# Eight DRAM copies of the M and decay rows, and three buffers for their transfers

**Profile.** One profiled execution on the slowest core, in us unless ns is written; L12 is line 12 of the kernel. 1 busy time (PEld: TensorE's weight loads), 2 busy tenths in 40 slices (PEclk: granted clock), 3 DMA queues, 4 the chain that ended last, 5 costly groups with the idle time before them and its releaser, 6 DMA issues. The chain is left out here.

```text
span 1866.5 us, 33538 instructions
## 1 busy us (share of the span) xinstructions
PE 1644.2 (88%) x10234; PEld 1303.6 (70%) x10251; DVE 1268.9 (68%) x2848; ACT 945.9 (51%) x2069; POOL 907.7 (49%) x1044
## 2 busy tenths in 40 slices
PE   5576829999969999999999999999999939999990
PEld 3376827777747778777777777777777727888870
DVE  5556866666657787887878888887888763443435
ACT  2243436666646666666666666666666622222210
POOL 2022334444336665676775766767667551222220
PEclk9687669999989999999999999999999968999995
DMA  6365224444452222222331322313322052222218
GB/s 235 87 136 104 56 93 156 164 146 161 154 169 79 75 86 74 73 80 87 97 97 52 97 86 83 97 54 105 93 82 74 24 161 64 72 68 69 72 56 273
DMA packets 115904, 190.83 MB, mean 102 GB/s; under 512 B 13312, under 2 KB 57472, under 8 KB 113472
## 3 DMA queue, kind: packets, MB, share of 16 engines
q1 hardware_dynamic: 104496, 167.29, 29.4%
q0 software_dynamic: 6480, 17.74, 2.6%
q10 hardware_dynamic: 4800, 4.20, 0.7%
HBM read 130.22 MB, written 58.89 MB: 101 GB/s over the span
## 5 line engine op out<-in xcount | busy, mean ns | idle before, releaser
L1871 POOL TENSOR_SCALAR xnT<-xnT,at_inverse_sums 128x512 f32<-128x512 f32 x512 | 346.8, 691 | 297.2 <-DVE at_inverse_sums L1738 296.3
L1522 PE MATMUL at_turned<-ident,xnT 128*128 128x128 f32 x2048 | 272.8, 274 | 2.5 <-POOL xnT L1871 1.9
L1522 PEld LDWEIGHTS at_turned<-ident,xnT 128*128 128x128 f32 x2048 | 236.3, 140 | 51.2 <-POOL xnT L1871 18.5
L1669 ACT ACTIVATE xnT<-at_scores_b,at_neg_max 128x512 f32<-128x512 f32 x256 | 176.6, 690 | 184.2 <-DVE at_neg_max L1744 182.5
L1744 DVE TENSOR_REDUCE at_neg_max<-at_scores_b 128x1 f32<-128x512 f32 x256 | 175.1, 684 | 20.7 <-PE at_scores_b L1514 18.8
L1669 ACT ACTIVATE xnT<-at_scores_a,at_neg_max 128x512 f32<-128x512 f32 x256 | 175.4, 685 | 0.1
L1744 DVE TENSOR_REDUCE at_neg_max<-at_scores_a 128x1 f32<-128x512 f32 x256 | 174.4, 681 | 0.2 <-PE at_scores_a L1514 0.2
L2387 POOL DMA_INDIRECT expert_result<-ex_y,ex_result_numbers x71 | 67.8, 955 | 216.5 <-DVE ex_result_numbers L2493 163.5
L1885 POOL TENSOR_TENSOR at_k_lo_twice<-at_k_raw,at_k_hi_twice 128x512 fp32r<-128x512 f32 x128 | 161.0, 1280 | 3.0 <-POOL rt_rows L2110 2.3
L2468 ACT ACTIVATE ex_hidden<-ex_h_psum 128x512 f32<-128x512 f32 x71 | 42.4, 597 | 206.1 <-PE ex_h_psum L2418 206.1
L1545 PE MATMUL at_out<-at_w,at_o_T 128*128 128x256 f32 x512 | 134.5, 385 | 8.3 <-DVE x_res L1759 7.6
(11 more groups left out here) (305 smaller groups left out, 3820.4 us busy)
## 6 DMA issues: line engine op xcount, KB each, us to landing
at_k_raw<-k_rows SPq DMA_DIRECT2D x256, 128.0 KB
v_rows<-bn_v_out SPq DMA_DIRECT2D x32, 512.0 KB, 2.8
k_rows<-bn_k_out SPq DMA_DIRECT2D x32, 512.0 KB, 2.9
at_w_q<-wq_halves SPq DMA_DIRECT2D x64, 256.0 KB, 2.9
at_v<-v_rows SPq DMA_DIRECT2D x16, 1024.0 KB, 5.0
ex_rows<-expert_in SPq DMA_DIRECT2D x72, 128.5 KB, 2.1
gate_raw_weights<-M_rows SPq DMA_DIRECT2D x16, 512.0 KB, 6.4
x_res<-in_x SPq DMA_DIRECT2D x8, 512.0 KB, 5.1
```

The source lines that it names most:

```text
L1522: last = pe.transpose(tp[hd][:, j, :], pr[:, m, hd, j * P:(j + 1) * P], k.ident[:])
L1669: act.activation(pr[:, m, hd, :], bank[:], ACT.Exp, bias=nmax[:, m, hd:hd + 1], accum_out=sums[:, m, hd:hd + 1]).then_inc(exped, 1)
L1871: pool.tensor_scalar(pr[:, m, hd, :], pr[:, m, hd, :], rinv[:, m, hd:hd + 1], 1.0, ALU.mult, ALU.mult).then_inc(normed, 1)
```

**Timings so far.**

- time, median of 3 runs: 1867.33 us (1865.33 to 1870.69)
- the profiled execution's own time, and its span: 1868.19 us, span 1866.5 us
- mLSTM units, first M load issued to last unit's product: about 80.4 to 233 us
- TensorE busy in the whole span: 1644.2 us (88%)
- VectorE busy: 1268.9 us (68%)
- M loads (16), issue to landing, lowest / median / highest: 4.7 / 6.6 / 18.8 us
- decay loads (32), issue to landing, lowest / median / highest: 2.7 / 7.3 / 10.1 us
- VectorE idle before `q_decayed`, ended by a decay load: 43.5 us in 9 waits
- GpSimd idle before the mask, ended by an M load: 103.4 us in 14 waits

**Task.**

```python
def _mlstm_parallel_stabilized(q, k, v, igate_preact, fgate_preact):
    log_fg = jax.nn.log_sigmoid(fgate_preact)
    cs = ...cumsum(log_fg)...
    log_D = where(causal, cs[t] - cs[s], -inf) + igate_preact[s]
    max_log_D = jnp.max(log_D, axis=-1, keepdims=True)
    D = jnp.exp(log_D - max_log_D)
    qk = jnp.einsum('bhsd,bhtd->bhst', q, k) / jnp.sqrt(dh)
    C = qk * D
    normalizer = jnp.maximum(jnp.abs(jnp.sum(C, axis=-1, keepdims=True)), jnp.exp(-max_log_D))
    return jnp.einsum('bhst,bhtd->bhsd', C / (normalizer + EPS_BACKEND), v)

x = x + tanh(g_xattn[0]) * _L0_xattn_ref(_layernorm(x), ctx, ctx, ...)    # the mLSTM
x = x + tanh(g_ffn[0])   * _L0_ffn_ref(_layernorm(x), ...)                # ternary FFN
x = x + tanh(g_xattn[1]) * _L1_xattn_ref(_layernorm(x), ctx, ...)         # 16-head attention
x = x + tanh(g_ffn[1])   * _L1_ffn_ref(_layernorm(x), ...)                # 8 experts, top 2
```

**Patch.** Both DRAM tensors hold each row eight times; partitions 16i to 16i + 15 read copy i of M, and 8i to 8i + 7 of each half read copy i of decay. The two heads of a unit lie next to each other in DRAM, so M is read in pieces of 4 KB in place of 2 KB. M and decay have three buffers each, and three units' rows are loaded before the first context rows; the first loads alternate between M and decay. Some semaphores of later stages are shared, to keep within their number.

```diff
+COPIES = 8
...
-        m_d = nc.dram_tensor("M_rows", (H0, B, S), F32, kind="Internal").ap()
-        f_d = nc.dram_tensor("decay_rows", (H0, B, S), F32, kind="Internal").ap()
+        m_d = nc.dram_tensor("M_rows", (COPIES, H0 // HP, B, HP, S), F32, kind="Internal").ap()
+        f_d = nc.dram_tensor("decay_rows", (COPIES, H0 // HP, B, HP, S), F32, kind="Internal").ap()
...
-        mb = gi.space[:, 0, :].rearrange("p (u r s) -> p u r s", u=2, r=2)
+        NM = 3
+        mb = [gi.space[:, 0, 2 * S * u:2 * S * (u + 1)].rearrange("p (r s) -> p r s", r=2) for u in range(2)]
+        mb.append(sb("M_third", [P, 2, S])[:])
...
-        fb = sb("decay", [P, 2, S])
+        fb = sb("decay", [P, NM, S])
...
                 def load_m(n):
-                    b, c, u = n // HP, n % HP, n % 2
-                    src = m_d[HP * c:HP * c + 2, b:b + 1, :].rearrange("r a s -> a r s").broadcast_to([P, 2, S])
-                    sp.dma_start(mb[:, u, :, :], src).then_inc(m_in[u], 16)
+                    b, c, u = n // HP, n % HP, n % NM
+                    src = m_d[:, c, b, :, :].rearrange("i r s -> i (r s)").unsqueeze(1).broadcast_to([COPIES, P // COPIES, 2 * S])
+                    sp.dma_start(mb[u].rearrange("p r s -> p (r s)"), src).then_inc(m_in[u], 16)
 
                 def load_f(n):
-                    b, c, u = n // HP, n % HP, n % 2
+                    b, c, u = n // HP, n % HP, n % NM
                     for r in range(2):
-                        sp.dma_start(fb[HD * r:HD * (r + 1), u, :],
-                                     f_d[HP * c + r, b:b + 1, :].broadcast_to([HD, S])).then_inc(f_in[u], 16)
+                        src = f_d[:, c, b, r, :].unsqueeze(1).broadcast_to([COPIES, HD // COPIES, S])
+                        sp.dma_start(fb[HD * r:HD * (r + 1), u, :], src).then_inc(f_in[u], 16)
 
                 for n in range(2):
                     load_m(n)
-                for n in range(2):
                     load_f(n)
+                load_m(2)
+                load_f(2)
                 sp.wait_ge(kw_done, 1)
                 load_kn(sp, 2)
                 for n in range(2, NU):
...
-                    sp.wait_ge(d_exp, n - 1)
-                    load_m(n)
-                    sp.wait_ge(st_done, n - 1)
-                    load_f(n)
+                    if n >= NM:
+                        sp.wait_ge(d_exp, n - NM + 1)
+                        load_m(n)
+                        sp.wait_ge(st_done, n - NM + 1)
+                        load_f(n)
...
             for h in range(H0):
-                sp.dma_start(m_d[h], m[32 * h:32 * h + B, :]).then_inc(spread, 16)
+                sp.dma_start(m_d[:, h // HP, :, h % HP, :].rearrange("i b s -> b i s"),
+                             m[32 * h:32 * h + B, :].unsqueeze(1).broadcast_to([B, COPIES, S])).then_inc(spread, 16)
             sp.wait_ge(a_step, 4)
             for h in range(H0):
-                sp.dma_start(f_d[h], f[32 * h:32 * h + B, :]).then_inc(spread, 16)
+                sp.dma_start(f_d[:, h // HP, :, h % HP, :].rearrange("i b s -> b i s"),
+                             f[32 * h:32 * h + B, :].unsqueeze(1).broadcast_to([B, COPIES, S])).then_inc(spread, 16)
```

More of the change, by code:

```diff
@@ L340, in mlstm_phase @@
         vcp = gi.psum
-        m_in, f_in = [sem("m_in0"), sem("m_in1")], [sem("f_in0"), sem("f_in1")]
+        m_in, f_in = [sem(f"m_in{u}") for u in range(NM)], [sem(f"f_in{u}") for u in range(NM)]
         masked, d_exp, qk_done, c_done, cv_done = (sem("masked"), sem("d_exp"), sem("qk_done"), sem("c_done"), sem("cv_done"))
@@ L452, in mask @@
                 def mask(n):
-                    u = n % 2
-                    pool.wait_ge(m_in[u], 16 * (n // 2 + 1))
+                    u = n % NM
+                    pool.wait_ge(m_in[u], 16 * (n // NM + 1))
                     stand_alone(pool, k)
-                    at = mb[:, u, :, :].rearrange("p r (j s) -> p (r j) s", j=NT)
+                    at = mb[u].rearrange("p r (j s) -> p (r j) s", j=NT)
                     pool.affine_select(out=at, in_=at, compare_op=ALU.is_ge, fill=huge, base=0,
@@ L483, in decay @@
                         for j in range(NT):
-                            last = act.activation(dt[:, u, r, j * P:(j + 1) * P], mb[:, u, r, j * P:(j + 1) * P], ACT.Exp,
+                            last = act.activation(dt[:, u, r, j * P:(j + 1) * P], mb[n % NM][:, r, j * P:(j + 1) * P], ACT.Exp,
                                                   bias=acol[:, j, HP * c + r, b:b + 1], scale=-1.0)
@@ L533, in q_decayed @@
                     b, c, u = n // HP, n % HP, n % 2
-                    dve.wait_ge(f_in[u], 32 * (n // 2 + 1))
+                    w = n % NM
+                    dve.wait_ge(f_in[w], 32 * (n // NM + 1))
                     dve.scalar_tensor_tensor(out=qf[:, u, P:S], in0=k.xnT[:, c, b * S + P:(b + 1) * S], scalar=HD ** -0.5,
-                                             in1=fb[:, u, P:S], op0=ALU.mult, op1=ALU.mult)
+                                             in1=fb[:, w, P:S], op0=ALU.mult, op1=ALU.mult)
                 def k_weighted(b):
@@ L549, in states @@
                     dve.wait_ge(ds_done, n + 1)
+                    w = n % NM
                     if n < 2:
-                        dve.wait_ge(f_in[u], 32)
+                        dve.wait_ge(f_in[w], 32)
                     step(dve.tensor_copy(st[:, u, 0, :], dsp[:, 0:2 * VW]))
@@ L554, in states @@
                         new = dve.scalar_tensor_tensor(out=st[:, u, j, :], in0=st[:, u, j - 1, :],
-                                                       scalar=fb[:, u, P * (j + 1) - 1:P * (j + 1)],
+                                                       scalar=fb[:, w, P * (j + 1) - 1:P * (j + 1)],
                                                        in1=dsp[:, 2 * VW * j:2 * VW * (j + 1)],
@@ L1452, in before @@
                 def before():
-                    sp.dma_start(rt.gw[:], d["gate_w"].rearrange("(c p) e -> p c e", p=P)).then_inc(rt.gw_in, 16)
+                    sp.dma_start(rt.gw[:], d["gate_w"].rearrange("(c p) e -> p c e", p=P)).then_inc(rt.gw_w1_in, 16)
                     load_wq(0)
@@ L1478, in body @@
                             sp.dma_start(rt.w1_lo[:, b, :, :].bitcast(F32),
-                                         d["w1"][b].rearrange("(c p) n -> p c n", p=P)).then_inc(rt.w1_in, 16)
+                                         d["w1"][b].rearrange("(c p) n -> p c n", p=P)).then_inc(rt.gw_w1_in, 16)
                         if p == GP_ and not last:
@@ L1483, in body @@
                             load_v(b + 1, 0)
-                batches(sp, before, body, lambda: sp.wait_ge(rt.w1_in, 16 * NE))
+                batches(sp, before, body, lambda: sp.wait_ge(rt.gw_w1_in, 16 * (NE + 1)))
             @block.tensor
@@ L1621, in body @@
                             if b == 1:
-                                pe.wait_ge(rt.gw_in, 16)
+                                pe.wait_ge(rt.gw_w1_in, 48)
                             make_logits(b - 1, s)
@@ L1952, in __init__ @@
         self.w1_lo = sb("w1_lo", [P, NE, DC, FE], F32R)
-        self.w1_in = sem("w1_in")
         self.xT = sb("rows_T", [P, DC, S])
@@ L1977, in __init__ @@
         self.turned, self.copied, self.logits, self.ranked = sem("turned"), sem("copied"), sem("logits"), sem("ranked")
-        self.rows_ready, self.numbered, self.made, self.gw_in = sem("rows_ready"), sem("numbered"), sem("made"), sem("gw_in")
+        self.rows_ready, self.made, self.gw_w1_in = sem("rows_ready"), sem("made"), sem("gw_w1_in")
         self.first_out, self.second_out = sem("first_out"), sem("second_out")
@@ L2109, in number @@
         self.rt.numbers += 1
-        self.pool.tensor_scalar(number, number, float(by), 1.0, ALU.add, ALU.mult).then_inc(self.rt.numbered, 1)
-        self.pool.wait_ge(self.rt.numbered, self.rt.numbers)
+        self.pool.tensor_scalar(number, number, float(by), 1.0, ALU.add, ALU.mult).then_inc(self.rt.made, 1)
+        self.pool.wait_ge(self.rt.made, MADE + 1 + self.rt.numbers)
     def renumber(self, r):
@@ L2245, in copy_rows_T @@
                         act.activation(rt.xT[:, c, :], tp[c][:], ACT.Copy).then_inc(rt.copied, 1)
-                act.wait_ge(rt.w1_in, 16 * NE)
+                act.wait_ge(rt.gw_w1_in, 16 * (NE + 1))
                 for e in range(NE):
```

**Outcome.** The edit cost 0.78% of the run time.

| | before | after |
|---|---|---|
| time, median of 5 runs each | 1870.27 us | 1883.51 us |
| ratio after / before, 95% interval | | 1.0078 (1.0055 to 1.0100), slower |
| the profiled execution's span | 1866.5 us | 1879.0 us |
| first M row stored, to first M load issued | 75.6 to 80.4 us | 75.5 to 94.7 us |
| first M load issued, to the last unit's weighing on VectorE | 80.4 to 228.0: 147.6 us | 94.7 to 241.5: 146.8 us |

The account below looks back on a forecast made before the run. VectorE was taken as critical in the mLSTM units, its long waits ending with the decay rows. Gains of 12 + 5 + 3 less 1 and 2 made 17 us, all on the path, for 1850 us, range 1838 to 1861.

Parts of the forecast that it names:

- The stores were priced at 1 us: Stores of the M and decay rows ahead of the mLSTM units: the larger stores were to cost about 1 us.
- The copies were to shorten each pair's loads by 3 us: M and decay loads behind the context rows: eight copies were to save 3 us in each of four pairs, 12 us.
- the repeated row: One row wanted by all sixteen DMA engines was to slow the loads; without it 1.3 MB should take about 6 us.
- The new order and the rows loaded ahead: Start of the mLSTM units: first decay use 5 us earlier, and some 3 us spared in the next two units.
- TensorE was to take back 2 us: mLSTM units: TensorE at its lower clock, then the later input, was to take back some 2 us.
- The rival outcome that the prediction named: Writing 128 partitions holds transfers, copies give nothing, stores and deeper first queue delay start 3 us: 1870 us; within 0.3%: 0.10.

**Why the prediction was wrong.**

The forecast was 1850 us, 17 us faster; the change made the kernel 13.2 us slower (1870.3 to 1883.5 us, ratio 1.0078, interval 1.0055 to 1.0100). The main cause has two parts of like size. Storing every M and decay row eight times started the mLSTM units 14.3 us later. Reading the eight copies as 8 groups of partitions kept half of the DMA engines idle (share 0.50 in the first loads), and cost about 14 us against reading one copy on all 128 partitions. Together they outweighed 15 us that the other parts of the change gained. "The stage" is here the time from the first load of M rows to the last unit's weighing of its scores. After it the traces of the kernels before and after, and of the six others that were run, all have 1637.5 to 1640.8 us left (before 1638.5), so the loss lies ahead of that point.

**The stores were priced at 1 us and cost 14.3.** The prediction gave the larger stores (128 KB in place of 16 KB, eight times) 1 us without working it out. The stage waits for them with the compute engines idle, and they took from 75.5 to 94.6 us where the old ones took from 75.6 to 80.4. With all eight copies stored but only one read the kernel took 1868.2 us, against 1853.7 us with one copy stored and read. The stores have 8 partitions outermost, and their 1 MB moved at 55 GB/s, with the 16 engines at 41% and 242 ns of an engine's time for each 2 KB packet. When each row was stored once and the copies were made by DRAM-to-DRAM transfers with an outermost size of 16, the same megabyte delayed the stage by 5.5 us. That the stores were on the path was right; the term was mis-sized fourteenfold, and a warning stood in the trace before: its 8 small stores already ran at 27 GB/s.

**The copies were to shorten each pair's loads by 3 us, 12 us in all, and lengthened them.** In four pairs of units the context rows stand in the queue ahead of M and decay, and go out when VectorE has ended `k_weighted`. The decay row was used 8.5, 9.5, 10.0 and 8.8 us after that end before, and 10.9, 9.5, 9.8 and 11.0 us after. Two steps failed here. First, the repeated row was not what held the old loads. With one copy, every partition reading the same row, but the two heads' rows together in 4 KB pieces, the times were 8.1, 7.8, 6.5 and 6.6 us, and the first loads ran at 281 GB/s where the old form, with the same buffers, ran at 172. Reading eight copies with the engines fully busy was no faster: 1872.2 us, against 1868.2 us with eight stored and one read. So the cause was in the form of the old loads (M in pieces of 2 KB from two rows 16 KB apart). Size and distance were not separated, nor the decay rows' places in DRAM, which changed with them. Second, the prediction passed over the form in which the copies are read, 8 groups of 16 partitions. With that outermost size the DMA engines are busy at 4 to 6 tenths in the loads in place of 7 to 9. Reading the copies with an outermost size of 16 and not 8 took the kernel from 1883.5 to 1872.2 us; changing it from 128 to 8 with one copy, and nothing else, took it from 1853.7 to 1876.3 us. This is what the Trainium skill says in "DMA: Bandwidth & Descriptors", in "Rules for kernel authors": an outermost dimension smaller than 16 confines the whole DMA to at most that many engines. The traces agree: while only M and decay were loaded the share was 0.50 with eight copies and 0.51 with one read by eights, 0.94 with one copy on 128 partitions, and 1.05 with size 16; in the stores it was 0.41.

**The new order and the rows loaded ahead were to give 8 us, and gave 2.8 at the start of the changed kernel.** With only the third buffers and the new order, and the old loads and stores, the kernel took 1863.1 us against 1869.1 (ratio 0.9967), 6 us less. Its trace places 4.2 us at the start, from the first M load to the third `k_weighted` (23.1 against 27.3 us), a loss of 2.0 us in the units behind it, and a gain of 3.5 us in the last unit, which ran at a higher TensorE clock (0.93 against 0.50) and waits for no load. In the changed kernel the start gained 2.8 us (24.5 us), with the first decay use 8.0 us after the first M load in place of 11.1. The way was right; the size was two to three times too large.

**TensorE was to take back 2 us, at its lower clock and by the later input.** In the traces it gave some back. The last unit took 11.8 us before, at a granted clock of 0.50 (1.2 GHz), and 9.0 us after, at 0.82 in the mean with its first 2.9 us at 1.00 (2.4 GHz): 2.7 us less. In the 13.8 us ahead of it TensorE had been busy for 12.1 us before and 11.3 us after. Why the clocks differ there is open, and there is one trace of each kernel. Against it stands one late pair without context rows, which takes 16.3 us instead of 14.7; that too is not explained.

**The rival outcome that the prediction named was half right.** It had the copies giving nothing and the stores and the deeper queue costing 3 us, for 1870 us. It had the direction, but also priced the stores far too low, and it had not the halved engines, which turned "nothing" into a loss.

The sum, by the ratios of four runs to the kernel before (0.01% is 0.19 us): third buffers and order 6 us faster (0.9967); M rows together in 4 KB pieces 10 us more (0.9914); eight-copy stores 16 us back (1.0001; 14.3 by the trace); reading the copies by eights 14 us on top (1.0078). The interval of the 0.9914 is the widest, 0.9887 to 0.9942, so the 10 and the 16 are each uncertain by about 5 us. The traces, without the last unit, give a like sum: buffers and order 2.2 us faster, M rows together 10.9 more, the stores 14.3 back by the later start and 1.2 in the loads, reading by eights 13.9 on top.

**What to carry to other kernels.**

Before costing a DMA by its bytes, read the outermost size of both its sides: splitting 128 partitions as 8 x 16 in order to read eight copies halved the engines and cost more than the copies could give, and a store of a few partitions on a stage's entry is priced by its own rows in the trace, not by a large load's. Here the 8 small stores before ran at 27 GB/s and the larger ones at 55. When a broadcasting load looks slow, try it first with rows that lie together and longer pieces, which here was worth 9 us by the medians and needs no copies. When two traces are compared, look at the granted clock of stretches without any load, as one such stretch differed here by 2.7 to 4 us between kernels. A change of several parts is best costed and tried part by part: this one held 15 us of gain, which two of its other parts turned into a loss of 13.

**What the hardware showed that was not expected.**

- 16 engines reading one and the same 4 KB row for 128 partitions, with 2 KB decay rows between, ran mostly at 250 to 500 GB/s (281 in the first loads); a repeated row is not slow by itself. In pieces of 2 KB from two rows 16 KB apart the same loads ran at 150 to 172 GB/s, with the engines about as busy.
- Read with an outermost size of 8, at half of the engines' share, one copy was slower than eight (143.6 against 137.8 us for the stage without its last unit); read with 16 or more it was not (122.7 and 123.9 against 125.9 and 126.9 us). Why it matters only there stays open.
- The last unit, the same work in every kernel and with no load to wait for, took 11.8 to 12.3 us where the granted clock was 0.50, and 8.2 to 9.2 us where it was 0.82 to 0.98.
- Stores of 2 KB rows from 8 partitions took 242 ns of engine time a packet; DRAM-to-DRAM copies of 4 KB took 182 ns.
